# Pair counts over half-chunk ranges of 20 nodes in place of whole-chunk ranges of 38

## The edit

The table of a chunk is made per half chunk (512 edges, even and odd tiles) over 20 receivers each, from the first receiver of that half. A tile's one-hot has 25 * 20 = 500 columns, and it goes into one product and one PSUM bank, that of its half. A stored table has 1,000 columns in place of 950. In the SAGE stages the 25 products take 2 x 20 columns, and two additions of 20 columns go to two addresses. The test that chooses this path requires narrower halves.

```diff
-PAIRS = HI * WIN
-HI0 = -(-HI // 2)
+HWIN = 20
+HPAIRS = HI * HWIN
+PAIRS = 2 * HPAIRS
...
-        at = GROUP * PAIRS // 2
+        at = GROUP * HPAIRS // 2
...
-        pair_iota = h_buf[0][:, 0:PAIRS // 2].bitcast(f16)
+        pair_iota = h_buf[0][:, 0:HPAIRS // 2].bitcast(f16)
...
-        BANKS = [(0, HI0 * WIN), (HI0 * WIN, PAIRS)]
+        BANKS = [(0, HPAIRS), (HPAIRS, PAIRS)]
...
                 for i in range(GROUP):
                     t = g * GROUP + i
-                    for bk, (lo, hi) in enumerate(BANKS):
-                        last = mm(pair_bank(q, bk)[:, 0:hi - lo], lo_oh[q][:, t, :], pair_oh[g][:, i, lo:hi],
-                                  start=t == 0, stop=t == TILES - 1)
+                    last = mm(pair_bank(q, t % 2)[:, 0:HPAIRS], lo_oh[q][:, t, :], pair_oh[g][:, i, :],
+                              start=t < 2, stop=t >= TILES - 2)
...
-                wait_all(pe, IDENT, (s["added"], c - 1), counts_in(s, c, u))
+                wait_all(pe, IDENT, (s["added"], 2 * c - 2), counts_in(s, c, u))
+                halves = pairs_in[u].rearrange("p (h k) -> p h k", h=2)
                 for hi in range(HI):
-                    last = mm(ps_zt[u % 2][0:PROWS, 0:WIN], parts_flat[:, hi * PROWS:(hi + 1) * PROWS],
-                              pairs_in[u][:, hi * WIN:(hi + 1) * WIN], start=hi == 0, stop=hi == HI - 1)
+                    last = mm(ps_zt[u % 2][0:PROWS, 0:2 * HWIN].rearrange("p (h w) -> p h w", h=2),
+                              parts_flat[:, hi * PROWS:(hi + 1) * PROWS],
+                              halves[:, :, hi * HWIN:(hi + 1) * HWIN], start=hi == 0, stop=hi == HI - 1)
...
             link(v.tensor_tensor(span_f[:, 0:2], top_f[:, :], base_f[:, :], ALU.subtract))
+            link(v.tensor_scalar(span_f[:, 0:2], span_f[:, 0:2], WIN / (HWIN - 0.5), None, ALU.mult))
...
-                step(v.tensor_copy(pair_iota, node_iota[:, 0:PAIRS]))
-                step(v.tensor_tensor(key_em.rearrange("p (c t) -> p c t", t=TILES),
-                                     dst_em[:, :].rearrange("p (c t) -> p c t", t=TILES),
-                                     bc(base_all[:, :, 0:1], [P, NCH, TILES]), ALU.subtract))
+                step(v.tensor_copy(pair_iota, node_iota[:, 0:HPAIRS]))
...
-                step(v.scalar_tensor_tensor(out=key_em, in0=src_bits, scalar=float(WIN), in1=key_em,
+                step(v.scalar_tensor_tensor(out=key_em, in0=src_bits, scalar=float(HWIN), in1=rel_em[:, :],
                                             op0=ALU.mult, op1=ALU.add))
...
             def add_sums(s, c, q):
-                at = dve.value_load(base_i[0:1, bass.ds(2 * c, 1)], min_val=0, max_val=N_NODES - 1)
+                b_at = [dve.value_load(base_i[0:1, bass.ds(2 * c + h, 1)], min_val=0, max_val=N_NODES - 1)
+                        for h in range(2)]
                 dve.wait_ge(s["seg"], c + 1)
-                wait(dve, s["added"], c)
-                tgt = agg2[0:PROWS, bass.ds(at, WIN)]
-                v.tensor_tensor(tgt, tgt, ps_zt[q][0:PROWS, 0:WIN], ALU.add).then_inc(s["added"], 1)
+                for h in range(2):
+                    wait(dve, s["added"], 2 * c + h)
+                    tgt = agg2[0:PROWS, bass.ds(b_at[h], HWIN)]
+                    v.tensor_tensor(tgt, tgt, ps_zt[q][0:PROWS, h * HWIN:(h + 1) * HWIN],
+                                    ALU.add).then_inc(s["added"], 1)
...
-                        dve.wait_ge(PH[p]["added"], NCH)
+                        dve.wait_ge(PH[p]["added"], 2 * NCH)
```

More of the change, by code:

```diff
@@ L63 @@
 NSTEP = 2 + 3 * NEWTON
-assert HALF == TILES * D and NCH * TILES <= 2 * HALF and HI0 * WIN <= 512 and WROWS <= P
+assert HALF == TILES * D and NCH * TILES <= 2 * HALF and HPAIRS <= 512 and WROWS <= P
 assert LOADS == 4 and SHARE * (NCH // 4) <= NPAD
```

## The computation

```python
def _sage_conv(x, edge_index, W_l, b, W_r, num_nodes):
    src, dst = (edge_index[0], edge_index[1])
    msg_sum = jax.ops.segment_sum(x[src], dst, num_segments=num_nodes)
    deg = jax.ops.segment_sum(jnp.ones((edge_index.shape[1],), x.dtype), dst, num_segments=num_nodes)
    agg = msg_sum / jnp.maximum(deg, 1.0)[:, None]
    return agg @ W_l + b + x @ W_r
...
x = _layernorm(x + _L0_gnn_ref(...))              # encoders and two message-passing steps
h = jax.nn.relu(_sage_conv(x, edge_index, W1_l, b1, W1_r, n))
out = _sage_conv(h, edge_index, W2_l, b2, W2_r, n)
```

## The kernel as it stood

| | us |
|---|---|
| time, median of 3 runs | 2930.33 (2929.45 to 2930.36) |
| span of the profiled execution | 2910.9 |
| TensorE busy | 2332.9 (80%) |
| VectorE busy | 1783.9 (61%) |
| GpSimd busy | 1633.3 (56%) |
| ScalarE busy | 641.4 (22%) |
| mean granted clock of TensorE | 0.858 |

### Its profile

The page is one execution under the profiler, slowest core; times in us unless marked ns, Lnnn a source line. Parts: engine busy times, 40 slices in busy tenths (PEclk is TensorE's granted clock), DMA queues, the critical chain, the costliest instruction groups (busy, mean ns, idle before and its releaser), DMA issues.

```text
span 2910.9 us, 64107 instructions
## 1 busy us (share of the span) xinstructions
PE 2332.9 (80%) x18493; PEld 1475.0 (51%) x18493; DVE 1783.9 (61%) x5758; ACT 641.4 (22%) x1051; POOL 1633.3 (56%) x1626
## 2 busy tenths in 40 slices
PE   1679989899989898775877788777877788877786
PEld 0446656565656565543444444444444443367485
DVE  3446666666666666456777777777877774433214
ACT  0123333333333333221222222212222222100100
POOL 1067777777777777307777777777777771000000
PEclk9999999999999999757999988889998886555565
DMA  1133333333333333113443343334433330066371
GB/s 43 38 71 80 79 80 79 80 79 80 80 82 80 83 79 80 47 39 94 96 98 96 94 96 97 93 94 97 98 93 94 92 94 18 3 169 170 83 223 39
DMA packets 264161, 248.29 MB, mean 85 GB/s; under 512 B 147998, under 2 KB 187040, under 8 KB 263956
## 3 DMA queue, kind: packets, MB, share of 16 engines
q1 hardware_dynamic: 212388, 194.52, 22.6%
q0 software_dynamic: 51712, 53.06, 11.8%
HBM read 189.04 MB, written 58.36 MB: 85 GB/s over the span
## 4 chain that ended last, share of the span: by engine, by line
PE 26%; POOL 24%; DMA 21%; issue 15%; DVE 6%; DVEq 3%; SPq 2%; ACT 2%; POOLq 0%; ACTq 0%
POOL edge_space L555 24%; DMA edge_space<-send_tab,idx_ring 12%; DMA idx_ring<-in_src_em 7%; PE ps_pre L901 3%; PE ps_seg L925 3%; PE ps_zt L843 2%; DVEq L1326 2%; PE ps_y L861 2%; PE ps_zt L992 2%; PE ps_pre L882 1%; DMA edge_space<-pairs_dram 1%; PE ps_y L764 1%; PE ps_pre L843 1%; PE ps_pre L889 1%; PE ps_misc L861 1%
## 5 line engine op out<-in xcount | busy, mean ns | idle before, releaser
L555 POOL DMA_INDIRECT edge_space<-send_tab,idx_ring x1616 | 1620.5, 1003 | 777.3 <-issue 480.1
L667 ACT ACTIVATE h_buf<-ps_pre,packed 128x512 f32<-128x512 f32 x303 | 208.2, 687 | 935.0 <-PE ps_pre L901 599.5
L1379 DVE TENSOR_REDUCE var_buf<-sq_buf 128x8 f32<-128x520 f32 x303 | 210.4, 694 | 305.5 <-ACT sq_buf L672 304.9
L882 PE MATMUL ps_pre<-ident,edge_space 128*128 128x128 f32 x808 | 141.1, 301 | 319.4 <-DMA edge_space<-send_tab,idx_ring 318.9
L925 PEld LDWEIGHTS ps_seg<-ohe_ring,edge_space 128*64 128x64 f32 x4848 | 298.9, 149 | 187.8 <-issue 180.9
L925 PE MATMUL ps_seg<-ohe_ring,edge_space 128*64 128x64 f32 x4848 | 342.5, 240 | 0.8 <-DVE agg L1407 0.8
L882 PEld LDWEIGHTS ps_pre<-ident,edge_space 128*128 128x128 f32 x808 | 93.5, 149 | 376.4 <-DMA edge_space<-send_tab,idx_ring 280.7
L901 PE MATMUL ps_pre<-e_ring,packed 128*128 128x512 f32 x404 | 263.2, 737 | 3.0 <-ACT e_ring L678 3.0
L861 PE MATMUL ps_y<-w_bd,h_buf 128*128 128x128 f32 x1624 | 246.1, 297 | 0.0
L992 PE MATMUL ps_zt<-edge_space 128*48 128x38 bf16 x5050 | 199.7, 200 | 42.0 <-DMA edge_space<-pairs_dram 15.5
L861 PEld LDWEIGHTS ps_y<-w_bd,h_buf 128*128 128x128 f32 x1624 | 206.2, 199 | 49.0 <-issue 49.0
(11 more groups left out here) (193 smaller groups left out, 3165.2 us busy)
## 6 DMA issues: line engine op xcount, KB each, us to landing
edge_space<-pairs_dram SPq DMA_DIRECT2D x202, 237.5 KB, 2.9
relb_ring<-rel_dram SPq DMA_DIRECT2D x202, 228.0 KB
edge_space<-send_tab,idx_ring POOLq DMA_INDIRECT x1616
e_dram<-e_ring SPq DMA_DIRECT2D x101, 256.0 KB
e_ring<-e_dram SPq DMA_DIRECT2D x101, 256.0 KB
pairs_dram<-edge_space SPq DMA_DIRECT2D x101, 237.5 KB
prw_ring<-recv_parts SPq DMA_DIRECT2D x404, 14.2 KB
attr_ring<-in_attr_fm SPq DMA_DIRECT2D x101, 32.0 KB
```

The lines of the kernel that those rows point to most:

```text
L555: nc.gpsimd.indirect_dma_start(out=ring[u][:, t, :], out_offset=None, in_=tab, in_offset=bass.IndirectOffsetOnAxis(ap=idx_ring[u][:, t:t + ...
L667: nc.scalar.activation(h_buf[i], ps_pre[i][:, :], ACT.Silu, bias=bias).then_inc(h, 1)
L882: last = mm(ps_pre[1][:, j * P:(j + 1) * P], ring[u][:, 2 * j:2 * j + 2, :].rearrange("p t d -> p (t d)"), ident[:, :], is_transpose=ring ...
L1379: v.tensor_reduce(out=var_buf[:, i, :], in_=sq_buf[i][:, :, :], axis=AX.X, op=ALU.add).then_inc(done, 1)
```

## On the chip

Run time went up by 5.9%.

The changed kernel takes 3105.8 us (median of 4 runs, 3103.5 to 3107.8) against 2930.35 us for the kernel before (median of 4 runs, 2929.5 to 2936.5). The ratio is 1.0594, 95% interval [1.0579, 1.0609]: 5.9% slower, 175 us. The profiled execution of the changed kernel took 3106.25 us with a span of 3104.1 us; that of before has a span of 2910.9 us, so that execution was some 17 us shorter than the timed runs of before (2929.5 us and up, if its span too is 2 us less than its time). In which stage the 17 us lie is not known, as no slower execution of it was profiled.

The account below looks back on a forecast made before the run. GpSimd was taken to bound counting, VectorE's instruction stream the first weighing stage and TensorE at half clock the second. 2930 - 20 + 91 + 81 = 3082 us, stated as 3080 us, range 3035 to 3115 us.

Parts of the forecast that it names:

- counting stage: Edge counting, paced by GpSimd's gathers: 51 us at stake if VectorE's one-hots explain their slower pace, 20 us of it taken as gain.
- VectorE's saving: Counting: half of the 493 ns off eight one-hots, near 1.7 us a chunk, not setting the pace.
- TensorE's saving: Counting: about half of the pair products goes, near 1.7 us a chunk, not setting the pace.
- Stage 2: First weighing stage, paced by VectorE's instruction stream: second load, checks, wait and addition cost 0.9 us a chunk, 91 us.
- Stage 3: Second weighing stage, bound by TensorE at half clock, 1.11 us a chunk: 0.1 us hidden, 0.8 us shows, 81 us.
- Larger tables and wider products: Second weighing stage: two more columns a product and 5% more bytes a load hide, costing nothing.

## Afterwards

### Why the prediction was right, and where it was off

The kernel has a counting stage (stage 1), in which GpSimd gathers and the pair tables are made, and two weighing stages (2 and 3), in which each of 101 chunks has its table multiplied by the node rows and the result added to the sums by VectorE. The main cause of the slowdown is that each chunk of the weighing stages now has a second address load and a second addition in VectorE's instruction stream, which already set the pace there. The time from one chunk to the next went from 1.00 to 2.02 us in the chain of waits of stage 2, and the two stages got 205 us longer. Of these, the second load is about 141 us: put alone into the kernel before, it cost 144 us of time. The second addition is about 64 us: with it left out the changed kernel's stages were 64 us shorter. With both additions kept but sent to one address, so that only one load is needed, the changed kernel came to 1.0027 of the kernel before.

Step by step:

- The counting stage was forecast at GpSimd's pace, with TensorE and VectorE off the path, and a gain of 20 us out of at most 51 (which is 8 x 101 times the unrounded difference of 0.064 us a gather; the 0.06 written there would give 48). It gained 17.9 us from first to last gather. The reason given, that VectorE's one-hots stretch the gathers, holds: with one-hots of 950 columns alone put back the stage took 1097.1 us again (1077.0 changed, 1094.9 before); with the products doubled instead it stayed at 1074.2 us. The size was a guess with no working behind it, and that it came so near is luck. The stretching can be seen gather by gather. From 1400 to 2200 us of the trace of before, 138 gathers overlap neither such a one-hot nor one of VectorE's other comparisons (L1310, L1368, L1373), and they take 0.94 us on average; 270 overlap one-hots only, and they take 1.02 us, up to 1.24. After the change these are 190 gathers of 0.95 us and 216 of 0.99 us, at most 1.07. The other comparisons stretch a gather more, to 1.12 us on average before and 1.11 us after, and the change leaves them. The Trainium skill, page "SBUF — State Buffer", section "Who interferes with whom", says that a VectorE instruction such as `tensor_scalar` in a mode that uses both ports shuts GpSimd out of them for its duration, and GpSimd writes the descriptors of its DMAs through them. The longer gathers beside one-hots agree with that; that it is the port was only argued, since no run changed the mode.
- VectorE's saving was put at near 1.7 us a chunk, from half of 493 ns in each of eight one-hots (which would be 1.97 us). It was less: 360 and 342 ns for 500 columns where 950 took 493 and 469 ns. That is about 1.0 us a chunk (8 x 0.13), and none of it lay on the path.
- TensorE's saving of about 1.7 us a chunk was likewise too high. Its busy time from 1400 to 2200 us fell from 633.93 us for 591 gathers to 598.25 us for 600, 8.6 to 8.0 us a chunk of 8 gathers. Its mean granted clock fell with the work, from 0.91 to 0.79 in that stretch, a mixture of the levels 1.2 and 2.4 GHz; with the products doubled it was 0.91 again. Meanwhile the products that the change did not touch took longer (those of one group, 4,848 in the trace, went from 240 to 247 ns, those of another, 808, from 301 to 325 ns), at no cost to the time.
- Stage 2 was forecast at VectorE's pace with 0.9 us more a chunk, 91 us. The mechanism held and the term was too small: 102.1 us, 1.01 us a chunk. The load with its steps is 0.71 us and the addition with its register step 0.30 us.
- Stage 3 was forecast as bound by TensorE at half clock, 1.11 us a chunk, so that 0.1 us would hide: 81 us. This step failed. It grew by 103.0 us, as stage 2 did, and with the second load alone it grew by 72 us, where stage 2 grew by 70. The forecast held TensorE's 1.11 us against VectorE's 1.00 us, and left out what VectorE's stream spends where its loop closes, once in four chunks. This timeline of the kernel before shows it (start us, us, engine, line):

```profile
2835.69 0.18 DVE L1330 TENSOR_TENSOR agg<-agg,ps_zt 48x38 f32 x1 [0.81 <-DVE agg L1330]
2836.69 0.19 DVE L1330 TENSOR_TENSOR agg<-agg,ps_zt 48x38 f32 x1 [0.81 <-PE ps_zt L992]
2837.68 0.19 DVE L1330 TENSOR_TENSOR agg<-agg,ps_zt 48x38 f32 x1 [0.81 <-PE ps_zt L992]
2838.96 0.18 DVE L1330 TENSOR_TENSOR agg<-agg,ps_zt 48x38 f32 x1 [1.09 <-PE ps_zt L992]
```

  The additions are 1.00, 0.99 and 1.28 us apart: (3 x 1.00 + 1.28) / 4 = 1.07 us a chunk, of the 1.10 us measured over the stage. The last 40 chunks keep this rhythm almost without a break, so there the additions come at the steps of VectorE's own stream. Among the first 60 some intervals are longer, by 3.5 us in all. From 2769 to 2791 us, the stretch that the forecast read, the profile's chain of waits goes not through VectorE but through TensorE's products and the loads of the tables, each of which starts when the products four chunks earlier are done:

```profile
2776.85 2.97 DMA edge_space<-pairs_dram
...
2779.96 1.17 PE ps_zt L992 x25
...
2781.30 2.90 DMA edge_space<-pairs_dram
```

  One such round, load and product, takes 4.45 us, 1.11 us a chunk for four chunks. So in stage 3 three limits were nearly tied: VectorE's stream at 1.07 us, TensorE's products, and the loads of the tables. A tie leaves some 3 us to hide in, and not 10. Where VectorE's stream was the limit, the profile still names TensorE (L992) as what ended the idle time before most additions: it does not count the sequencer's load and register steps, which fill that time, as busy.
- Larger tables and wider products were forecast to cost nothing. The tables load 5% more bytes; with one load for both additions the chunks of both stages came 1.19 us apart, save where the loop closes, and all of that is VectorE's stream, so the tables hid even at that pace.

In sum, forecast -20 + 91 + 81 = 152 us against 175 us between the medians and 193 us between the traces. The weighing stages alone were 33 us more than forecast (205 against 172): about 0.1 us a chunk by which the load and the addition were sized too small, some 22 us in 202 chunks, and the 0.1 us a chunk that stage 3 was to hide, some 10 us. Both errors point the same way. The measured time lies 9 us below the upper end of the range, and the difference between the traces, added to 2930 us, would lie above it: the direction and the main cause were foreseen, but that the range held owes something to luck.

### What to carry to other kernels

Look for engine registers loaded in a loop before splitting one small instruction with a dynamic address into two: here an addition of 168 to 186 ns carried a load of 0.7 us in the same engine's stream, and halving the data halved none of it. A stage whose engine is busy for only 15 to 30% of the time, as VectorE was in windows of the changed kernel's weighing stages, can still be bound by that engine: compare the steps of its sequencer in the chain of waits with the interval between chunks. And when two engines have nearly the same interval, a busy share near 100% on one does not show that it sets the pace, nor how much would hide behind it: work out the other's interval over a whole turn of its loop, the loop's end included.

### What was not expected of the hardware

The one-hot on VectorE (128 partitions, f16 in, bf16 out) has a large fixed part: 458 ns for 950 columns and 342 ns for 500 (medians), so about 0.26 ns a column and 0.21 us fixed, an estimate from these two. TensorE's mean granted clock in the counting stage went from 0.91 to 0.79 when its products were halved, and back to 0.91 when they were doubled again, while the stage's length followed the one-hots and not this clock. And with the address register shared by two additions the second started 0.20 us after the first, with registers of their own 0.30 us after.
